# A block of four graph layers on eight cores: the wide activations of the second layer are made turned

## The chip, the cores and the metric

The kernel runs on the 8 cores of one Trainium2 chip. Each core has 16 graphs of its own and all the weights; nothing passes between cores. The time is that of the slowest core, in device microseconds (us).

## What is computed

128 graphs with 128 nodes and 256 features pass through four layers, each followed by a residual add and a layer norm (LN) over the features. Cut to what matters, in float32, for one graph with its adjacency `adj` (n x m):

```python
# layer 0, three graph convolutions
h1 = relu(adj @ (x @ W1) + b1); h2 = relu(adj @ (h1 @ W2) + b2)
x  = LN(x + adj @ (h2 @ W3) + b3)
# layer 1, hypergraph convolution, twice; H = (adj != 0), w = adj[0, :]
Dn = 1 / (H @ w);  Be = 1 / H.sum(0)
K  = H @ diag(Be) @ H.T
h  = relu(Dn[:, None] * (K @ (x @ W1h.T)) + b1h)          # 512 wide
h  = LN(h) * gamma + beta                                 # over the 512
x  = LN(x + (Dn[:, None] * (K @ (h @ W2h.T)) + b2h) + x)
# layer 2, attention-like weights of the nodes (softmax over nodes) times a value
q, k, v = split(x @ W_qkv);  s = sum((q @ k.T / 8) * adj, -1)
x  = LN(x + softmax(s, nodes)[:, None] * v)
# layer 3, two hops with a transition matrix made from exp(leaky_relu(...)) * adj
x  = LN(x + relu(x @ Wk[0] + T @ x @ Wk[1] + T @ T @ x @ Wk[2] + biases))
```

The change touches layer 1, and the first steps of the first graphs.

## The kernel before

A core works through its 16 graphs in 8 pairs (0 to 7); a tile holds both graphs of a pair, 128 nodes or features on the partitions. Every matrix product whose operands matter is made from a leading and a trailing part of each operand: ScalarE (ACT) copies a tile into a type that TensorE takes in one pass (`..._hi`), VectorE (DVE) or GpSimd (POOL) subtracts it from the original (`..._lo`), and `mm3` (L576) issues three matmuls, lines 577 to 579. Products whose stationary side is a plain f32 tile, and transposes against `ident`, are issued directly (L585, L592, L681, L700, L715, L741, L760, L777, L783).

There are no loops over pairs in the program. Each engine and SyncE's DMA queue (SP) has a table, `PE_PLAN`, `ACT_PLAN`, `DVE_PLAN`, `POOL_PLAN`, `SP_PLAN` (L35 to L211), with a due time for each step and each pair; `in_order` (L277) sorts a table's steps by due time and the engine issues them in that order. The due times do nothing else: what makes an engine wait is the semaphores in each step (`after`, L254), and every queue is strictly in order. Steps of different pairs are interleaved freely. The 8 banks of PSUM are handed to TensorE's steps in turn (`take`, L554), so a step waits until the step eight places before it has been read.

Layer 1 of a pair p runs so:

- `incidence`, `edge_inv` (DVE), `weight`, `inc_w` (POOL) make H and the scaled H; `k` (TensorE, L675) makes K and, in a 129th column, the degrees H @ w; ACT copies both into `kdeg` (L879). DVE makes `deg_inv` = 1/degree (L1075 to L1086), a column with one value for each node.
- `kx` (L684): K times x1, out turned (features on the partitions); ACT and DVE split it into `kxT`.
- `widen0`, `widen1` (L690): one graph each, 128 nodes x 512, six matmuls 512 wide; the stationary side is kxT, the moving side the weight.
- `h_pre` (DVE, L1093): times `deg_inv`, plus the bias row, into `h_act`; `relu` (ACT, L890); `stats_h` and `moments_lnh` (DVE) with the mean and variance over the 512, and `root_h` (POOL) with 1/sqrt.
- `turn_h0`, `turn_h1` (L696): four transposes each, 128x128; `hT_hi` (ACT) and `hT_lo` (DVE) split the result.
- `narrow0`, `narrow1` (L703): twelve matmuls 256 wide each, against the centred weight `w2c`; `s` (DVE) multiplies by 1/sqrt and adds a row, `mix0`, `mix1` (L712) multiply by K, and `r1` (DVE, L1121) multiplies by `deg_inv` and adds the residual.

For pairs 0 to 3 the trailing parts `h1_lo` and `h2_lo` of layer 0 are made by DVE, for pairs 4 to 7 by POOL. Six `setup_fill` steps issue three matmuls of `ident` each, four of them ahead of the second `h1`, two after the last product.

Of the kernel before, what the change touches and what calls it, by code (L numbers as in the profile page):

```python
# [25 lines left out]
FILLS = 6  # L26
P = 128
# [9 lines left out]
    "ax": (5.76, 8.51, 11.95, 20.06, 27.14, 36.17, 53.84, 65.03),  # L37
    "setup_fill0": 7.21,
    "setup_fill4": 7.86,
# [3 lines left out]
    "s2": (14.22, 22.33, 28.44, 37.03, 47.62, 57.51, 72.97, 86.54),  # L43
    "setup_w2_sums": 15.63,
    "as2": (17.36, 24.87, 32.12, 43.51, 51.57, 67.03, 83.14, 90.22),
    "s3": (20.93, 29.85, 42.11, 52.44, 60.92, 79.46, 92.57, 120.64),
    "gcn": (24.17, 34.06, 50.87, 59.35, 65.89, 85.84, 100.00, 132.91),
    "kx": (31.25, 41.25, 64.16, 72.11, 87.95, 104.25, 111.58, 142.90),
    "setup_wa": 32.98,
# [12 lines left out]
    "score": (101.14, 114.73, 131.55, 148.92, 155.74, 172.19, 179.45, 187.85),  # L62
# [3 lines left out]
    "s_row": (128.09, 151.41, 165.32, 179.23, 187.63, 194.02, 202.47, 206.38),  # L66
# [6 lines left out]
}  # L73
ACT_PLAN = {
    "adjT_hi": (4.06, 20.58, 30.55, 47.09, 52.76, 66.59, 66.94, 107.80),
    "ax_hi": (7.42, 11.07, 14.43, 23.03, 30.90, 42.81, 54.91, 66.10),
# [11 lines left out]
    "kx_hi": (34.34, 42.32, 65.23, 73.18, 89.02, 105.32, 114.06, 143.97),  # L88
# [5 lines left out]
    "setup_hops": 59.62,  # L94
    "setup_w_qkv": 62.44,
# [4 lines left out]
    "setup_w_s": 102.91,  # L100
# [1326 lines left out]
```

## Time and profile before

| | us |
|---|---|
| three runs | 225.67, 225.92, 227.47; median 225.92 |
| the profiled execution, its time | 225.47 |
| its span on the slowest core, from first to last instruction | 223.7 |
| spans of the eight cores | 222.6 to 223.7 |
| TensorE busy; DVE; ACT; POOL | 215.3; 161.5; 145.2; 124.0 |

So 1.8 us of the profiled execution lie around its span. In the rows, PE is TensorE's matmuls and PEld its weight loads. A busy PE is not a full PE: matmuls are pipelined, so one that is shown for 280 ns can be followed by the next after 117 ns; it is the distances between starts that add up to the time. A plain f32 matmul shows as two instructions (x8 for four matmuls), a transpose as one.

### The profile page before, as it was taken

The page shows a single profiled execution, that of the slowest core. Times are in us where ns is not written, and L with a number is a line of the kernel's source. Part 1 is how long each engine was busy: PE and PEld are TensorE (multiplying, and loading weights), DVE is VectorE, ACT ScalarE, POOL GpSimd, SP SyncE. Part 2 cuts the span into 40 slices and gives each one's busy share as a digit, 9 for nine tenths or more (in the row PEclk, how much of TensorE's full clock was granted, in tenths as well). Part 3 has the DMA queues.
Part 4 walks back from the last instruction along what each step waited for, and adds up shares of the span by engine and source line. Part 5 has one row for each costly group of instructions (what it writes and reads, how often), then busy time and mean ns, then how long its engine had stood idle before and what let it go on. Part 6 is the DMA issues. An engine that isn't in the chain of part 4 may idle for free.

```text
span 223.7 us, 5137 instructions; the slowest of 8 cores (222.6 to 223.7 us)
## 1 busy us (share of the span) xinstructions
PE 215.3 (96%) x1592; PEld 204.9 (92%) x1592; DVE 161.5 (72%) x513; ACT 145.2 (65%) x339; POOL 124.0 (55%) x227
## 2 busy tenths in 40 slices
PE   7899999999999999999999999999999999999990
PEld 7897999999999999999999999999999999998980
DVE  0444548479565769759899877967879788996894
ACT  3347678677498458565758656755668588786740
POOL 2113576994985979874544793560375616254433
PEclk9999999999999999999999999999999999999998
DMA  4979448010000000000000000000000010011112
GB/s 109 234 208 293 95 121 254 14 47 0 3 0 0 4 0 0 4 0 0 0 4 1 3 0 0 4 1 0 3 0 23 29 47 0 4 48 48 50 47 94
DMA packets 9022, 10.03 MB, mean 45 GB/s; under 512 B 930, under 2 KB 7588, under 8 KB 8996
## 3 DMA queue, kind: packets, MB, share of 16 engines
q1 hardware_dynamic: 8996, 9.71, 15.4%
q8 instruction: 13, 0.21, 0.4%
q14 instruction: 13, 0.11, 0.2%
HBM read 7.61 MB, written 2.10 MB: 43 GB/s over the span
## 4 chain that ended last, share of the span: by engine, by line
PE 83%; issue 5%; DVE 4%; DMA 3%; POOL 2%; SPq 1%; ACT 0%; POOLq 0%; DVEq 0%
PE bank L577 19%; PE bank L578 18%; PE bank L579 18%; PE bank L592 9%; PE bank L700 3%; PE bank L715 3%; DMA x_in<-in_x 3%; PE bank L585 3%; PE bank L783 2%; PE bank L681 2%; PE bank L777 2%; PE bank L733 1%; DVE x L1164 1%; PE bank L615 1%; PE bank L741 1%
## 5 line engine op out<-in xcount | busy, mean ns | idle before, releaser
L1320 POOL TENSOR_SCALAR ln_var_eps<-ln_mean_var 128x2 f32<-128x2 f32 x31 | 7.1, 230 | 42.4 <-DVE ln_mean_var L1022 41.8
L838 ACT ACTIVATE x<-x,ln_shift,ln_rstd 128x256 f32<-128x256 f32 x48 | 26.3, 598 | 6.6 <-POOL ln_shift L1328 6.5
L1323 POOL TENSOR_TENSOR ln_rstd<-ln_var_eps,neg_half 128x2 f32<-128x2 f32 x31 | 22.3, 719 | 2.6
L577 PE MATMUL bank<-w_hop_hi,x3T_hi 128*128 128x256 f32 x64 | 19.0, 296 | 0.4 <-DVE x3T_lo L1030 0.4
L577 PE MATMUL bank<-w2c_hi,hT_hi 128*128 128x256 f32 x64 | 18.9, 296 | 0.0
L579 PE MATMUL bank<-w_hop_hi,x3T_lo 128*128 128x256 f32 x64 | 18.0, 281 | 0.0
L1016 DVE BATCH_NORM_STATS2 ln_stats<-x 128x6 f32<-128x256 f32 x48 | 17.8, 413 | 0.2
L578 PE MATMUL bank<-w_hop_lo,x3T_hi 128*128 128x256 f32 x64 | 17.9, 280 | 0.0
L579 PE MATMUL bank<-w2c_hi,hT_lo 128*128 128x256 f32 x64 | 17.9, 279 | 0.0
L578 PE MATMUL bank<-w2c_lo,hT_hi 128*128 128x256 f32 x64 | 17.9, 279 | 0.0
L1099 DVE SCALAR_TENSOR_TENSOR h_act<-bank,deg_inv,hyp_b_row 128x512 f32<-128x512 f32 x16 | 11.9, 742 | 7.6 <-issue 5.9
L577 PE MATMUL bank<-hyp_w1T_hi,kxT_hi 128*128 128x512 f32 x32 | 13.5, 422 | 0.0
L810 ACT ACTIVATE hT_hi<-bank 128x512 fp32r<-128x512 f32 x16 | 9.5, 592 | 5.6 <-PE bank L700 5.4
L577 PEld LDWEIGHTS bank<-w_hop_hi,x3T_hi 128*128 128x128 f32 x64 | 12.1, 189 | 0.9 <-issue 0.8
L579 PE MATMUL bank<-hyp_w1T_hi,kxT_lo 128*128 128x512 f32 x32 | 12.6, 395 | 0.0
L578 PE MATMUL bank<-hyp_w1T_lo,kxT_hi 128*128 128x512 f32 x32 | 12.6, 395 | 0.0
L1118 DVE SCALAR_TENSOR_TENSOR h_w<-bank,lnh_rstd,hyp_shift 128x256 f32<-128x256 f32 x16 | 7.5, 477 | 6.5 <-PE bank L579 6.2
L1344 POOL TENSOR_TENSOR alphaT<-e_exp,adjT 128x256 f32<-128x256 f32 x8 | 6.4, 799 | 10.5 <-ACT e_exp L947 10.5
L578 PEld LDWEIGHTS bank<-w_hop_lo,x3T_hi 128*128 128x128 f32 x64 | 12.1, 189 | 0.1
L577 PEld LDWEIGHTS bank<-w2c_hi,hT_hi 128*128 128x128 f32 x64 | 12.1, 189 | 0.1
L578 PEld LDWEIGHTS bank<-w2c_lo,hT_hi 128*128 128x128 f32 x64 | 12.1, 189 | 0.1
L579 PEld LDWEIGHTS bank<-w2c_hi,hT_lo 128*128 128x128 f32 x64 | 12.0, 188 | 0.0
(180 smaller groups left out, 830.1 us busy)
## 6 DMA issues: line engine op xcount, KB each, us to landing
x_in<-in_x SPq DMA_DIRECT2D x8, 256.0 KB, 4.3
out<-y SPq DMA_DIRECT2D x7, 256.0 KB, 2.2
adjT<-in_adjT SPq DMA_DIRECT2D x8, 128.0 KB, 7.0
x<-in_w SPq DMA_DIRECT2D x3, 256.0 KB, 6.9
qkv<-in_w_hop SPq DMA_DIRECT2D x2, 384.0 KB, 6.1
y_pair<-in_hyp_w2T SPq DMA_DIRECT2D x1, 512.0 KB, 9.8
h_act<-in_hyp_w1T SPq DMA_DIRECT2D x1, 512.0 KB, 9.4
bk_rows<-in_dif_bk SPq DMA_DIRECT2D x1, 384.0 KB, 4.2
```

Of the source, the lines that this page charges most:

```text
L577: mm(dst, lhsT[0], rhs[0], start=start, stop=False)
L578: mm(dst, lhsT[0], rhs[1], start=False, stop=False)
L579: return mm(dst, lhsT[1], rhs[0], start=False, stop=stop)
L585: last = turn(dst[:, at:at + N], src[:, g, c * P:(c + 1) * P], ident[:])
L592: last = mm(dst[:, at:at + N], src[:, g, c * P:(c + 1) * P], mix[:, g, 0:N], start=True, stop=True)
L810: return nc.scalar.activation(dst, src, ACT.Copy)
L838: nc.scalar.activation(buf[p][:, g, :], buf[p][:, g, :], ACT.Identity, bias=shift[n][p][:, g:g + 1], scale=rstd[n][p][:, g:g + 1]).then_in ...
L1016: v.bn_stats(stats[n][p][:, g, :], src).then_inc(stated[n].sem, 1)
L1099: v.scalar_tensor_tensor(h_act[p][:, g, :], bank_of(f"widen{g}", p)[:, 0:DH], deg_inv[p][:, g:g + 1], hyp_b1_row[:], ALU.mult, ALU.add).th ...
L1118: v.scalar_tensor_tensor(h_w2[p][:, g, :], bank_of(f"narrow{g}", p)[:, 0:F], rstd["lnh"][p][:, g:g + 1], hyp_shift[:], ALU.mult, ALU.add). ...
L1320: gp.tensor_scalar(var_eps[n][p][:], mean_var[n][p][:, :, 1], EPS, None, ALU.add).then_inc(averaged[n].sem, 1)
L1323: gp.tensor_tensor(rstd[n][p][:], var_eps[n][p][:], neg_half[:], ALU.pow).then_inc(rooted[n].sem, 1)
```

## The change

1. `widen` makes the activations turned: the stationary side is now a slice of the weight, the moving side kxT of both graphs, 24 matmuls 256 wide in place of 12 that are 512 wide. The result has the 512 features on the partitions, as `narrow` needs it, so `turn_h` goes. Bias and ReLU are one ACT activation for each of the four slices, straight out of PSUM (bias a column). `h_pre` goes.
2. The factor 1/degree, which in this layout runs along the row, is moved into K: `deg_inv` is written to DRAM and read back to all partitions as a row (`deg_out`, `deg_in`), and POOL multiplies K by it (`kscale`) before `kx`. Since `mix` uses the same K, `r1` is a plain add. For pairs 0 and 1 ACT's queue issues the two DMAs, for the others SP's.
3. The LN of the 512: `sq` (ACT) squares the activations in place once they are split, `q_add` (DVE) adds the four slices in two instructions, `turn_q` (TensorE) makes two transposes, and `q_red` (DVE) sums along the row. The mean comes from `narrow`, which has two more columns of ones (258 wide) and a small instruction for each graph (`neg_m`). POOL's `root_h` has four small instructions in place of two.
4. ax, h1 and s2 of pair 0 work in halves, with a bank and a signal each.
5. `h1_lo` and `h2_lo` of pairs 4 to 7 move from POOL to DVE. `hyp_b1` is loaded as a column (512 separate values) in place of a spread row. Semaphores are merged.
6. All tables are new. `ROWS_BY_PE` is 0, so the code for `score_out`, `s_row_out` and the like is not used.

The diff, cut to its core (the first two numbers of a table's row are pairs 0 and 1):

```diff
 PE_PLAN = {
...
-    "ax": (5.76, 8.51, 11.95, 20.06, 27.14, 36.17, 53.84, 65.03),
-    "h1": (9.46, 12.82, 18.22, 25.74, 34.76, 49.03, 62.76, 74.38),
-    "setup_fill2": 10.87,
-    "k": (11.52, 19.63, 23.74, 28.01, 60.05, 91.08, 101.36, 111.15),
-    "kx": (31.25, 41.25, 64.16, 72.11, 87.95, 104.25, 111.58, 142.90),
-    "widen1": (39.84, 46.22, 70.70, 81.73, 98.17, 112.45, 130.15, 152.93),
-    "turn_h0": (44.38, 62.32, 77.62, 94.84, 105.12, 117.75, 134.04, 159.12),
-    "mix0": (58.92, 75.78, 93.97, 109.42, 122.48, 131.77, 151.63, 170.89),
-    "hop1": (135.88, 160.26, 174.24, 183.61, 190.88, 197.49, 205.51, 208.97),
-    "y0": (139.73, 155.95, 172.84, 176.53, 189.47, 196.08, 202.69, 209.84),
-    "hop2": (145.25, 164.46, 177.93, 186.33, 193.16, 201.61, 208.00, 211.79),
+    "setup_fill2": 5.76,
+    "setup_fill1": 7.00,
+    "setup_fill0": 7.64,
+    "setup_fill4": 8.29,
+    "k": (8.94, 13.28, 17.39, 32.20, 73.20, 81.85, 106.00, 107.73),
+    "ax": (9.38, 12.42, 13.72, 17.83, 36.15, 37.88, 47.71, 58.19),
+    "setup_fill3": 10.24,
+    "h1": (11.01, 15.99, 19.56, 26.10, 38.75, 43.34, 55.92, 68.75),
+    "kx": (46.14, 57.33, 67.02, 80.12, 92.17, 106.87, 125.16, 136.28),
+    "widen1": (52.25, 64.21, 76.44, 90.33, 101.40, 113.27, 130.46, 142.90),
+    "turn_q": (63.29, 72.98, 84.83, 99.78, 111.65, 123.89, 138.56, 157.79),
+    "mix0": (67.88, 77.85, 91.73, 105.13, 118.62, 131.87, 145.38, 167.57),
+    "y0": (127.44, 148.45, 158.22, 177.85, 185.80, 192.41, 197.92, 204.00),
+    "hop1": (135.41, 156.92, 169.58, 179.25, 187.20, 195.43, 199.76, 206.80),
+    "hop2": (144.52, 160.28, 172.86, 182.23, 190.89, 200.63, 202.91, 208.89),
...
 ACT_PLAN = {
...
+    "deg_out": (23.60, 41.12, None, None, None, None, None, None),
+    "deg_in": (33.06, 44.99, None, None, None, None, None, None),
...
 POOL_PLAN = {
...
+    "kscale": (43.56, 55.27, 61.92, 77.79, 90.41, 104.28, 122.56, 134.06),
...
 SP_PLAN = {
...
+    "deg_out": (None, None, 52.77, 61.76, 79.91, 92.77, 113.57, 122.56),
+    "deg_in": (None, None, 56.63, 65.62, 83.78, 96.64, 117.44, 126.43),
...
-                rows_by(bank[:, 0:DH], kxT[p], hyp_w1T, g).then_inc(widen_ps.sem, 1)
-
-            def turn_h(g, p):
-                bank = take(f"turn_h{g}", p)
-                after(pe, relu_sb, p, g + 1)
-                for h in range(HC):
-                    last = turn(bank[:, h * N:(h + 1) * N], h_act[p][:, g, h * P:(h + 1) * P], ident[:])
+                for i in range(HC // 2):
+                    h = half * (HC // 2) + i
+                    for c in range(FC):
+                        last = mm3(bank[:, i * G * N:(i + 1) * G * N], part(hyp_w1T, ALL, c, slice(h * P, (h + 1) * P)),
+                                   part(kxT[p], ALL, c, ALL, ALL), start=(c == 0), stop=(c == FC - 1))
...
+            def turn_q(p):
+                bank = take("turn_q", p)
+                after(pe, squares_added, p)
+                for g in range(G):
+                    last = turn(bank[:, g * N:(g + 1) * N], h_act[p][:, 0, g * N:(g + 1) * N], ident[:])
...
-                    last = mm3(bank[:, 0:F], part(hT[p], ALL, g, h, ALL), part(w2c, ALL, h, ALL),
+                    last = mm3(bank[:, 0:F + 2], part(hT[p], ALL, h, g, ALL), part(w2c, ALL, h, ALL),
...
+            def relu(half, p):
+                after(act, widen_ps, p, half + 1)
+                after(act, q_ps, h_act.before(p))
+                for i in range(HC // 2):
+                    h = half * (HC // 2) + i
+                    last = nc.scalar.activation(h_act[p][:, h, :], bank_of(f"widen{half}", p)[:, i * G * N:(i + 1) * G * N],
+                                                ACT.Relu, bias=hyp_b1_col[:, h:h + 1])
...
+            def square(half, p):
+                after(act, hT_lo, p, half + 1)
+                rows = of_half(h_act[p], half)
+                nc.scalar.activation(rows, rows, ACT.Square).then_inc(squared.sem, 1)
...
+            def deg_out(p):
+                after(act, deg_spread, p - 1)
+                after(act, deg_done, p)
+                act.dma_start(deg_dram[p], deg_inv[p][:], allow_slow_non_contiguous=True).then_inc(deg_spread.sem, 16)
+            def deg_in(p):
+                after(act, deg_spread, p, 16)
+                after(act, k_scaled, deg_row.before(p))
+                act.dma_start(deg_row[p][:].rearrange("p n g -> p (n g)"),
+                              deg_dram[p].rearrange("n g -> (n g)").partition_broadcast(P)).then_inc(deg_spread.sem, 16)
...
+            def add_squares(p):
+                after(dve, squared, p)
+                v.tensor_tensor(h2[:, 0:2, :], h2[:, 0:2, :], h2[:, 2:4, :], ALU.add).then_inc(squares_added.sem, 1)
+                after(dve, squares_added, p, 1)
+                v.tensor_tensor(h2[:, 0, :], h2[:, 0, :], h2[:, 1, :], ALU.add).then_inc(squares_added.sem, 1)
...
+            def k_scale(p):
+                after(pool, deg_spread, p)
+                after(pool, k_sb, p)
+                scaled = kdeg[p][:, :, 0:N]
+                gp.tensor_tensor(scaled, scaled, deg_row[p][:].rearrange("p n g -> p g n"), ALU.mult).then_inc(k_scaled.sem, 1)
```

## Rows read from the trace of the kernel before

**Rows 1.** The page, part 1: busy time, share of the span and instructions of each engine.

```profile
PE 215.3 (96%) x1592; PEld 204.9 (92%) x1592; DVE 161.5 (72%) x513; ACT 145.2 (65%) x339; POOL 124.0 (55%) x227
```

**Rows 2.** The waits of PE: for whom, us in total, times, longest.

```profile
PE bank L592 <- DMA x_in<-in_x: 0.8, 1, 0.8
...
PE bank L577 <- DVE x3T_lo L1030: 0.4, 1, 0.4
```

**Rows 3.** Windows, one stretch of 40 us: busy time of each engine, granted clock, DMA.

```profile
60.00:100.00 40.00, 40.00 (x304) 38.32 (x303) 27.80 (x77) 27.31 (x56) 32.43 (x51) 1.00 0.00 1
```

**Rows 4.** The chain that ended last: start, us, what.

```profile
46.80 0.44 PE bank L700 x4
```

**Rows 5.** Timeline of PE: start, length, line, operation, out<-in, count.

```profile
110.99 0.40 PE L578 MATMUL bank<-hyp_w1T_lo,kxT_hi 128*128 128x512 f32 x1
...
111.93 0.40 PE L579 MATMUL bank<-hyp_w1T_hi,kxT_lo 128*128 128x512 f32 x1
...
203.91 0.28 PE L578 MATMUL bank<-w_s_hop_lo,x3T_hi 128*128 128x258 f32 x1
...
205.11 0.29 PE L579 MATMUL bank<-w_s_hop_hi,x3T_lo 128*128 128x258 f32 x1
...
214.14 0.28 PE L578 MATMUL bank<-w_hop_lo,x3T_hi 128*128 128x256 f32 x1
...
215.31 0.28 PE L579 MATMUL bank<-w_hop_hi,x3T_lo 128*128 128x256 f32 x1
```

**Rows 6.** Timeline of PE, the first 14 us.

```profile
5.52 1.41 PE L571 MATMUL bank<-ident 128*128 128x128 f32 x6
...
6.76 1.06 PE L592 MATMUL bank<-adjT,x_in 128*128 128x128 f32 x8
...
10.84 0.36 PE L577 MATMUL bank<-axT_hi,w_hi 128*128 128x256 f32 x1
...
12.33 0.83 PE L571 MATMUL bank<-ident 128*128 128x128 f32 x6
...
13.00 0.61 PE L681 MATMUL bank<-incT_w,incT 128*128 128x129 f32 x4
```

**Rows 7.** Timeline of PE and DVE, the end.

```profile
213.05 1.13 PE L777 MATMUL bank<-s_y,alphaT 128*128 128x257 f32 x4
...
215.91 1.13 PE L783 MATMUL bank<-hop,alphaT 128*128 128x256 f32 x4 [0.32 <-DVE hop L1190]
...
216.17 0.68 DVE L1197 TENSOR_TENSOR y<-bank,bk_sum 128x512 f32<-128x512 f32 x1
```

**Rows 8.** Groups by line and form: busy, mean ns of one, idle before and releaser.

```profile
L850 ACT ACTIVATE h1T_raw<-bank,vec_cols 128x256 f32<-128x256 f32 x16 | 6.7, 472 | 2.3 <-PE bank L579 2.3
...
L810 ACT ACTIVATE h1T_hi<-h1T_raw 128x512 fp32r<-128x512 f32 x8 | 5.1, 633 | 0.7
...
L700 PE MATMUL bank<-ident,h_act 128*128 128x128 f32 x64 | 9.6, 272 | 0.0
...
L1099 DVE SCALAR_TENSOR_TENSOR h_act<-bank,deg_inv,hyp_b_row 128x512 f32<-128x512 f32 x16 | 11.9, 742 | 7.6 <-issue 5.9 <-PE bank L579 1.6
...
L1016 DVE BATCH_NORM_STATS2 lnh_stats<-h_act 128x6 f32<-128x512 f32 x16 | 10.8, 678 | 1.1 <-ACT h_act L892 1.1
...
L1030 DVE TENSOR_TENSOR h2T_lo<-h2T_raw,h2T_hi 128x512 fp32r<-128x512 f32 x4 | 2.7, 685 | 1.8 <-ACT h2T_hi L810 1.8
...
L1323 POOL TENSOR_TENSOR lnh_rstd<-lnh_var_eps,neg_half 128x2 f32<-128x2 f32 x8 | 5.8, 722 | 0.7
...
L1304 POOL TENSOR_TENSOR incT_w<-incT,edge_inv 128x256 f32<-128x256 f32 x8 | 4.9, 616 | 10.9 <-DVE edge_inv L1073 10.8
```

**Rows 9.** The DMA queue's own waits.

```profile
SPq L517 <- DMA w_rows_dram<-w_rows: 3.1, 1, 3.1
```

**Rows 10.** DMA issues: KB each, median us to landing.

```profile
y_pair<-in_hyp_w2T SPq DMA_DIRECT2D x1, 512.0 KB, 9.8
...
hyp_shift<-w_rows_dram SPq DMA_DIRECT2D x1, 128.0 KB, 3.7
```

More of the change, by code:

```diff
@@ L26 @@
 FILLS = 6
+ROWS_BY_PE = 0
 P = 128
@@ L254, in after @@
 def after(eng, signal, pair, k=None):
-    if pair >= 0:
+    if pair >= signal.first:
         eng.wait_ge(signal.of(pair), signal.at(pair, k))
@@ L475, in graph_block_kernel @@
         setup_read = {"setup_w2_sums": (w2_rows_sb, 1), "setup_wa": (wa_sb, 2)}
-        takes = [use for use in in_order(PE_PLAN) for _ in range(2 if use[0] in ("hop1", "hop2") else 1)]
+        takes = [use for use in in_order(PE_PLAN) for _ in range(2 if use[0] in ("hop1", "hop2") or use in (("ax", 0), ("h1", 0)) else 1)]
         bank_turn = {}
@@ L650, in s2_ @@
                 pe.wait_ge(*lo_made["w2"])
-                after(pe, h1_lo, p)
-                weigh(bank, h1T[p], w2).then_inc(s2_ps.sem, 1)
+                first = p == 0
+                after(pe, h1_lo, p, 1 if first else 2)
+                for at in range(G * FC):
+                    g, c = at // FC, at % FC
+                    if first and at == 1:
+                        after(pe, h1_lo, p, 2)
+                    last = mm3(bank[:, g * F:(g + 1) * F], part(h1T[p], ALL, c, g, ALL), part(w2, ALL, c, ALL),
+                               start=(c == 0), stop=(c == FC - 1))
+                last.then_inc(s2_ps.sem, 1)
             def as2(p):
@@ L841, in ax_hi_ @@
             def ax_hi_(p):
+                after(act, h1_ps, axT.before(p))
+                if p == 0:
+                    for c in range(FC):
+                        after(act, ax_ps, p, c + 1)
+                        copy(axT[p][0][:, c, :, :].rearrange("p g n -> p (g n)"),
+                             bank_of("ax", p, c)[:, 0:G * N]).then_inc(ax_hi.sem, 1)
+                    return
                 after(act, ax_ps, p)
-                after(act, h1_ps, axT.before(p))
-                copy(flat(axT[p][0]), bank_of("ax", p)[:]).then_inc(ax_hi.sem, 1)
+                copy(flat(axT[p][0]), bank_of("ax", p)[:]).then_inc(ax_hi.sem, 2)
             def rectified(p, bank, raw_, hi, col, ps, sb_, hi_sig, used, hi_used):
@@ L853, in rectified @@
                 after(act, sb_, p)
-                copy(flat(hi[p][0]), flat(raw_[p])).then_inc(hi_sig.sem, 1)
+                copy(flat(hi[p][0]), flat(raw_[p])).then_inc(hi_sig.sem, hi_sig.per)
             def h1(p):
                 act.wait_ge(*const_in["vec_cols"])
+                if p == 0:
+                    for c in range(FC):
+                        after(act, h1_ps, p, c + 1)
+                        nc.scalar.activation(h1T_raw[p][:, c, :, :], bank_of("h1", p, c)[:, 0:G * N], ACT.Relu,
+                                             bias=b1_col[:, c:c + 1]).then_inc(h1_sb.sem, 1)
+                        after(act, h1_sb, p, c + 1)
+                        copy(h1T[p][0][:, c, :, :], h1T_raw[p][:, c, :, :]).then_inc(h1_hi.sem, 1)
+                    return
                 rectified(p, bank_of("h1", p), h1T_raw, h1T, b1_col, h1_ps, h1_sb, h1_hi, h1_lo, s2_ps)
@@ L1050, in h1_lo_ @@
             def h1_lo_(p):
+                after(dve, s2_ps, h1T.before(p))
+                for c in range(FC) if p == 0 else ():
+                    after(dve, h1_hi, p, c + 1)
+                    v.tensor_tensor(h1T[p][1][:, c, :, :], h1T_raw[p][:, c, :, :], h1T[p][0][:, c, :, :].bitcast(F32),
+                                    ALU.subtract).then_inc(h1_lo.sem, 1)
+                if p == 0:
+                    return
                 after(dve, h1_hi, p)
-                after(dve, s2_ps, h1T.before(p))
                 trailing(flat(h1T[p][1]), flat(h1T_raw[p]), flat(h1T[p][0]), h1_lo)
@@ L1102, in stats_h, with hT_lo_ @@
-            def stats_h(g, p):
-                after(dve, relu_sb, p, g + 1)
-                measure("lnh", p, g, h_act[p][:, g, :])
-            def hT_lo_(g, p):
-                after(dve, hT_hi, p, g + 1)
-                after(dve, narrow_ps, hT.before(p), g + 1)
-                trailing(hT[p][1][:, g, :, :].rearrange("p h n -> p (h n)"), bank_of(f"turn_h{g}", p)[:],
-                         hT[p][0][:, g, :, :].rearrange("p h n -> p (h n)"), hT_lo)
+            def hT_lo_(half, p):
+                after(dve, hT_hi, p, half + 1)
+                after(dve, narrow_ps, hT.before(p))
+                part = slice(half * (HC // 2), (half + 1) * (HC // 2))
+                trailing(hT[p][1][:, part].rearrange("p h g n -> p (h g n)"), h_act[p][:, part].rearrange("p h n -> p (h n)"),
+                         hT[p][0][:, part].rearrange("p h g n -> p (h g n)"), hT_lo)
@@ L1112, in s_, with mean_off_ @@
+            def mean_off_(g, p):
+                after(dve, narrow_ps, p, g + 1)
+                after(dve, averaged["lnh"], row_mean.before(p), 1)
+                v.tensor_scalar(row_mean[p][:, g:g + 1], bank_of(f"narrow{g}", p)[:, F:F + 1], 1.0 / DH, None,
+                                ALU.mult).then_inc(row_mean_made.sem, 1)
             def s_(g, p):
```

467 lines of the change are left out of this document (277 added, 190 removed), and 143 rows, old and new, of tables (ACT_PLAN, DVE_PLAN, PE_PLAN, POOL_PLAN).

## The prediction, made blind

> **What bounds the kernel now.** I read the busy times first: TensorE 96% of the span, the next engine 72% [rows 1]. A busy share doesn't show that an engine sets the time, so next came its waits: after the start it waits for others only twice, 0.8 us for the x of pair 1 and 0.4 us for a trailing part near the end (and 0.3 us for the last product's operand) [rows 2]. The windows agree: in a stretch of 40 us TensorE is busy for all 40, at full granted clock, while ACT and DVE have 27 and 28 us of work and POOL 32 [rows 3]. The chain that ended last runs through TensorE's own instructions there; each group of four transposes of `turn_h` stands in it with 0.44 us, 16 such groups in all, the first at 46.80 and the last at 167.15 [rows 4]. So what leaves TensorE's stream leaves the time, as long as no wait takes its place; what leaves another engine is worth nothing by itself.
>
> **The stream of TensorE.** The price of a matmul is the distance to the next start, not its shown length.
>
> - `turn_h` goes: 16 groups x 0.44 = -7.0 us [rows 4]. `turn_q` adds two transposes for each pair; at the same 0.44 for four, 8 x 0.22 = +1.8.
> - `widen`: 12 matmuls of 512 columns become 24 of 256. The 512 wide start every (111.93 - 110.99) / 4 = 0.235 us; the 256 wide every (215.31 - 214.14) / 10 = 0.117, with new weights loaded each time as well [rows 5]. 24 x 0.117 = 2.81 against 12 x 0.235 = 2.82: 0. The bounds are -0.3 and +0.5 us over the 8 pairs (3 ns either way for 192 matmuls).
> - `narrow`: 258 columns in place of 256. Matmuls of 258 start every (205.11 - 203.91) / 10 = 0.120 [rows 5], 3 ns more; 24 x 8 x 0.003 = +0.6.
>
> Sum: -7.0 + 1.8 + 0.6 = -4.6 us.
>
> A rule of the Trainium skill would make much more of the first term. TensorE: Matmul & The Clock Gate, section Part 4: PE-mode transpose, gives a 128x128 transpose in a kernel about 275 ns. The trace shows that number too, 272 ns, but as the length of an instruction [rows 8]; four of them take 0.44 us of the stream [rows 4]. By the length the 48 fewer transposes would be 13.1 us, by the distance 5.3. It stands as a rival below.
>
> **The opening.** Now the warm-up ends at 5.52, a fill takes 1.24 until ax of pair 0 starts at 6.76, and h1 of pair 0 starts at 10.84, held by ax of pair 1 ahead of it, which waits for its x (the 0.8 us wait) [rows 2, 6]. In the new order there are four more fills after the first, at (13.00 - 12.33) = 0.67 each [rows 6]: 6.76 + 4 x 0.67 = 9.44. Then k of pair 0 (four instructions of about 128 columns, so 0.44 like four transposes [rows 4]) gives 9.9, and ax, eight such instructions, takes 0.9. Its first half is done at some 10.5; a copy and a subtraction of 256 columns (below the 0.47 us of an ACT activation of that size [rows 8]) let h1 start at about 11.45, 0.6 later than now. Before h1 the old order has done two ax (1.8), the new one ax and k (1.35): +0.45. The fill after h1 (0.67) is gone. Sum +0.6 + 0.45 - 0.67 = +0.4. Bounds: -0.6 (everything ready when the fills end and less lost) and +1.6 (x of pair 0, now the third load instead of the second, is late by the time of one more 256 KB load). That ax is now in halves matters only for this one pair.
>
> **The end.** Now y0 of pair 7 lies between hop1 (213.05) and hop2 (215.91), and TensorE stands from about 215.31 + 0.12 to 215.91, some 0.5 us [rows 5, 7]. In the new order y0 comes before hop1, and what hop2 waits for is the chain sum, reciprocal, two multiply-adds on DVE. Now y0's twelve matmuls begin at 215.31 - 11 x 0.117 = 214.02, so hop1 takes up to 0.97 us, and its multiply-adds come at the earliest a little before hop2 could start; the due times, whose distances elsewhere agree with the trace within 2% (202.3 from the first h1 to the last hop2, 205.1 in the trace [rows 6, 7]), put hop2 2.1 behind hop1. So 1.1 us stand open in place of 0.5: +0.6. In return DVE has no longer to do y0 (0.68 us, from 216.17 to 216.85) behind the last product: its next instruction could start with hop2's first result, about 0.3 earlier: -0.3. The rest of the tail is as it was. Sum +0.3; bounds 0 and +1.
>
> **What must stay hidden.** ACT: four ReLUs of 256 (4 x 0.47) for two of 512 (some 0.63 each), +0.6 a pair, and two squares of 512, +1.3 (0.63 each, the length of such a copy [rows 8]); together +15 us, 145 to 160, 73% of some 220. DVE: `h_pre` and `stats_h` go (2 x 0.74 + 2 x 0.68 = 2.8 a pair), two adds and a reduction come. I take the adds at 0.69 and 0.4, since the first is as long as a subtraction of 512 (0.685 [rows 8]), the reduction at 0.4, small ones 0.5: -0.8 a pair; the eight h1_lo and h2_lo bring 8 x 0.69 = 5.5. It stays near 161. POOL loses those eight and gains `kscale`, near the 0.62 us of a 256 wide product (its operand is read with a stride, so up to twice that) and two small instructions. No engine comes near TensorE.
>
> By latency: between widen1 and mix0 of a pair there is now a chain: ReLU 0.9, copy 0.63, subtraction 0.69, square 0.63, adds 1.1 (at most 1.4), transposes 0.3, reduction 0.4 (at most 0.7), four small instructions on POOL (the root 0.72 [rows 8], at most 2.9 in all), multiply-add 0.5: 6.6 to 8.6 us. In the new order the work of other pairs between them is at least 12.2 us long (pair 1: 77.85 - 64.21 - 1.4). The cover left for in-order queues is 3.6 us or more; without it each microsecond of excess is a microsecond of time. That much of a queue ahead of a step is rare where ACT and DVE are busy for two thirds.
>
> The degrees: 2 KB took 3.1 us to DRAM [rows 9], the spread of rows back 3.7 [rows 10], with issue and `kscale` some 8 to 8.5 us. SP's `deg_out` lies 11.6 us (pair 6) to 18.4 us (pair 3) ahead of `kx`. Behind it on SP stand only the last load of x (4 us ahead of its ax, if deg_out isn't held) and later the stores. On ACT `deg_in` of pair 1 stands 3.9 us behind its deg_out, against 3.1: hidden by 0.8; if the write were slower, ACT would stand and with it the copies of kx and s2 behind it. `kx` of pair 0 comes 15 us later than before, which is no loss: TensorE has layer 0 of the next pairs to do. I cost all this at 0, with 0.3 us for one more wait of the kind seen now.
>
> **Sum.** -4.6 + 0.4 + 0.3 + 0.3 = -3.6. From the profiled 225.47: 221.9 (span 220.1). The median of the runs shown is 225.92, 0.45 above its profiled execution; on that scale it is 222.3. I predict 222.1, between the two.
>
> **The rivals.**
>
> A. The gain is turned into waits. TensorE is now so tightly supplied that 5 us less work lets it run into operands: ACT has 15 us more, and each pair's chain is longer. For it speaks that trailing parts already hold TensorE once near the end, where the last pairs have little of other pairs to fill in [rows 2]; against it the cover of 12.2 us. At 0.25 us a pair, 2 us: 224.1. That is no change by what can be told, 1% of 225.9, or 2.3 us.
>
> B. Slower: the way of the degrees through DRAM. Place: `kscale` ahead of `kx`, POOL and then TensorE in order behind it. It decides once both trips take more than 11.6 - 1.2 = 10.4 us. A large load took 9.8 to land when the queue was full [rows 10]; if 128 separate 8-byte pieces and their spread took that twice, pair 6 would be late by 9.8 + 9.8 + 1.2 - 11.6 = 9.2, and since a late pair shifts all behind it, the time would be about 222 + 8 = 230. Against it: 3.1 and 3.7 us for the like, and the DMA engines stand idle from 60 to 100 us (0.00 of their time [rows 3]).
>
> C. A transpose costs its length: 13.1 - 5.3 = 7.8 us more go, 214.1 on the profiled scale. Rows 4 say no.
>
> D. The change doesn't do what it says for the stream: 256 wide matmuls with weights as stationary side cost more than half a 512. At the upper bound of 0.117 + 0.003 it is 0.5 us; only if a weight load for each 256 columns set the distance (the loads are shown busy for 204.9 us / 1592, or 0.129, in the mean [rows 1], 0.012 more) would 192 of them cost 2.3 us. But the 256 wide ones of rows 5 load weights each time too and keep 0.117, so this stays inside the range.
>
> **Chances.** Forecast (219.8 to 223.6) 0.74, A 0.18, B 0.06, C 0.01, and 0.01 for an opening better than my bound. Faster by over 1% (below 223.6): 0.75; within 1%: 0.18; slower by over 1%: 0.07. The range from 219.8 takes in the lower bounds of opening and widen (-1.0 and -0.3, with the wait of 0.3 left out, and a little more on the side of the median) and reaches into A, to 225.0.
>
> **What would show it.** Right: TensorE's stream from the first h1 to the last hop2 205.1 - 4.6 (the stream) - 0.7 (the fill) + 0.4 (k behind and ax of pair 1) + 0.6 (the open end) + 0.3 (a wait) or so, near 201; TensorE busy for all of every window of 40 us; widen's matmuls 0.117 apart; h1 of pair 0 at 11.2 to 11.7; the two waits at the end not above 1.5 us. Wrong: a wait of TensorE on POOL's `kdeg` (B), on `hT_lo`, `h_w` or the squares (A), or an h1 of pair 0 later than 12.5 because x of pair 0 lands late.

## The result and the profile after

The changed kernel takes 240.3 us, the kernel before 225.9 beside it: a ratio of 1.060, interval 1.051 to 1.069. (240.3 is the median of four executions, one of which, 254.4 us, fell in a slower state of the chip and is left out of the ratio; the other three took 238.9 to 241.2.) The forecast was 222.1, so sign and size are both wrong. The spans of the cores in the profiled execution say at once that this isn't a matter of the instruction stream alone, which is the same on all of them:

```profile
core 0: 237.8 us, clock 0.971
...
core 4: 230.1 us, clock 0.975
core 5: 221.2 us, clock 0.991
```

Core 5 comes within 1.1 us of what was predicted (a span of 220.1), core 0 takes 16.6 us longer with the same instructions. Core 5 is the exception: in the two other executions behind the ratio no span is below 233.8. The two are read side by side. First the page of core 0, its busy times and the slices of TensorE and its clock; before, TensorE was busy 96% of the span [rows 1].

```profile
PE 214.8 (90%) x1640; PEld 207.5 (87%) x1640; DVE 166.1 (70%) x523; ACT 158.8 (67%) x374; POOL 131.2 (55%) x244
...
PE   7999999952999998989999969979999999999960
...
PEclk9999999995699999999999999999999999999996
```

There is a hole at a fifth of the span, and the clock falls there. On core 5 TensorE is busy 211.1 us, 4.2 less than before; core 0 has 3.7 us more than core 5, which the clock explains in part, as shown below.

```profile
PE 211.1 (95%) x1640; PEld 205.2 (93%) x1640; DVE 164.9 (75%) x523; ACT 158.6 (72%) x374; POOL 133.5 (60%) x244
```

The waits of TensorE on core 0 (for whom, us in total, times, longest), to be held against [rows 2]:

```profile
PE bank L637 <- ACT s L879: 7.3, 1, 7.3
PE bank L637 <- issue: 4.8, 3, 2.3
PE bank L866 <- POOL neg_half L1404: 1.5, 1, 1.5
PE bank L852 <- DVE hop L1337: 1.0, 1, 1.0
PE bank L784 <- DVE h_w L1259: 0.7, 1, 0.7
PE bank L622 <- DVE h1T_lo L1148: 0.6, 1, 0.6
```

Core 5 has of these the start (1.5), the 1.0 of the end and 0.6 at L784, and both have 0.2 more; the first two lines are missing on core 5. L637 is the line of both `kx` and `as2`. The 7.3 us is `as2` of a later pair, waiting for ACT's copy of s2; the 4.8 us are three `kx`, for which the profile names nobody. Why ACT was late is in its timeline, core 0 (start, length, line, operation; in brackets the idle time ahead of it and what ended it):

```profile
42.35 0.36 ACTq L1028 DMA_DIRECT2D deg_dram<-deg_inv  x1
...
45.49 0.60 ACT L879 ACTIVATE s_hi<-bank 128x512 fp32r<-128x512 f32 x1
55.46 0.33 ACTq L1033 DMA_DIRECT2D deg_row<-deg_dram  x1
55.91 0.84 ACT L927 ACTIVATE h1T_raw<-bank,vec_cols 128x256 f32<-128x256 f32 x2 [9.82 <-DMA deg_dram<-deg_inv]
...
57.40 0.58 ACT L879 ACTIVATE s<-bank 128x512 f32<-128x512 f32 x1
```

ACT issues the write of pair 1's degrees at 42.35 and next has to issue their spread, which waits for the write. The write takes 13.1 us, so ACT stands for 9.8, and the copies queued behind it stand as well. On core 5 the same stretch:

```profile
41.62 0.33 ACTq L1028 DMA_DIRECT2D deg_dram<-deg_inv  x1
...
47.26 0.33 ACTq L1033 DMA_DIRECT2D deg_row<-deg_dram  x1
47.71 0.84 ACT L927 ACTIVATE h1T_raw<-bank,vec_cols 128x256 f32<-128x256 f32 x2 [2.40 <-DMA deg_dram<-deg_inv]
```

There the write takes 5.6 us and ACT stands 2.4, and TensorE has no wait from it. The second pair of lines that differ are the landings (KB each, median us), core 0 first, then core 5; the nearest of before was 3.7 [rows 10]:

```profile
deg_row<-deg_dram SPq DMA_DIRECT2D x6, 128.0 KB, 10.1
...
deg_dram<-deg_inv SPq DMA_DIRECT2D x6, 1.0 KB, 3.0
```

```profile
deg_row<-deg_dram SPq DMA_DIRECT2D x6, 128.0 KB, 4.5
...
deg_dram<-deg_inv SPq DMA_DIRECT2D x6, 1.0 KB, 3.4
```

The row of degrees is thus late for POOL's product, and the product for `kx`. What TensorE waited for on core 0, POOL and DVE say (their waits):

```profile
POOL kdeg L1478 <- DMA deg_row<-deg_dram: 11.0, 4, 4.1
```

```profile
DVE y_pair L1117 <- DMA hyp_shift<-w_rows_dram: 8.1, 1, 8.1
```

The second line is a bystander: the spread of the w2 rows, which the kernel before had too, lands late beside the degrees' traffic and holds DVE for 8.1 us in the same hole. Which of these queues holds TensorE differs from core to core. On cores 1, 3, 4 and 7 it is `as2` behind ACT, as on core 0 (7.8, 3.5, 5.7 and 5.5 us). On core 6 it is DVE, held by the w2 rows, and on core 2 the load of x of pair 7, which stands behind SP's waits for the degrees (TensorE's waits, core 6, then core 2):

```profile
PE bank L622 <- DVE h1T_lo L1148: 6.8, 1, 6.8
```

```profile
PE bank L685 <- DMA x_in<-in_x: 7.6, 1, 7.6
```

Last, windows of core 0 (us, busy us of PE, PEld, DVE, ACT and POOL, granted clock, DMA share, GB/s), where before a busy stretch had 1.00 [rows 3]:

```profile
50.00:60.00 10.00, 2.67 (x17) 2.51 (x16) 3.85 (x17) 3.79 (x8) 1.18 (x3) 0.66 0.41 36
60.00:70.00 10.00, 10.00 (x74) 10.00 (x74) 5.15 (x9) 8.32 (x17) 8.14 (x8) 0.83 0.17 29
```

TensorE is idle for most of 50 to 60, and its granted clock falls to the lower of its two levels, 1.2 GHz. It comes back only during the next window, at 63.4. Matmuls of 256 columns start 0.21 us apart after the hole, against 0.117 at 2.4 GHz [rows 5]; TensorE's timeline on core 0:

```profile
60.61 0.41 PE L622 MATMUL bank<-w_hi,h1T_hi 128*128 128x256 f32 x1
60.82 0.41 PE L623 MATMUL bank<-w_lo,h1T_hi 128*128 128x256 f32 x1
```

So the 16.6 us between the two cores are, from their waits, 7.3 + 4.8 + 0.6 and 0.1 more at L784, 12.8. Of the other 3.8 the lower clock is 2.5: the steps from 58.13 to 63.38 take 5.25 us, and the same kinds of step take 2.8 at the higher clock (0.81 for such an `as2`, 1.51 for twelve such matmuls, 4 x 0.117 for the rest; core 0, from 65.79 on). The last 1.3 were not followed to one place. (By the mean clocks the clock would be 237.8 x 0.029 - 221.2 x 0.009 = 4.9; some of that falls on idle time and costs nothing.)

### The profile page after: what moved, and what is told of

The parts are those of the page before. It is cut to its first block and busy times, and to the rows that moved or that the text cites. A ratio compares the mean times of both kernels' runs of the same rounds, so it can differ in the third digit from the quotient of the medians.

```text
span 237.8 us, 5334 instructions; the slowest of 8 cores (221.2 to 237.8 us)
## 1 busy us (share of the span) xinstructions
PE 214.8 (90%) x1640; PEld 207.5 (87%) x1640; DVE 166.1 (70%) x523; ACT 158.8 (67%) x374; POOL 131.2 (55%) x244
## 5 line engine op out<-in xcount | busy, mean ns | idle before, releaser
L622 PE MATMUL bank<-w2c_hi,hT_hi 128*128 128x258 f32 x64 | 19.0, 296 | 0.0
L622 PE MATMUL bank<-kxT_hi,hyp_w1T_hi 128*128 128x256 f32 x64 | 18.5, 289 | 0.0
L981 ACT ACTIVATE h_act<-bank,hyp_b_col 128x256 f32<-128x256 f32 x32 | 13.4, 471 | 7.5 <-PE bank L624 4.6
L623 PE MATMUL bank<-w2c_lo,hT_hi 128*128 128x258 f32 x64 | 18.2, 284 | 0.0
L624 PE MATMUL bank<-w2c_hi,hT_lo 128*128 128x258 f32 x64 | 18.1, 283 | 0.0
L623 PE MATMUL bank<-kxT_lo,hyp_w1T_hi 128*128 128x256 f32 x64 | 18.0, 282 | 0.0
L624 PE MATMUL bank<-kxT_hi,hyp_w1T_lo 128*128 128x256 f32 x64 | 18.0, 281 | 0.0
L1148 DVE TENSOR_TENSOR hT_lo<-h_act,hT_hi 128x512 fp32r<-128x512 f32 x16 | 12.2, 768 | 5.7 <-ACT hT_hi L879 5.7
L637 PE MATMUL bank<-adjT,s 128*128 128x128 f32 x64 | 9.5, 296 | 7.3 <-ACT s L879 7.3
L637 PEld LDWEIGHTS bank<-adjT,s 128*128 128x128 f32 x64 | 8.7, 208 | 7.6 <-issue 7.5
L1440 POOL TENSOR_TENSOR x<-x_in,b_b_rows 128x512 f32<-128x512 f32 x8 | 10.4, 1300 | 8.1 <-DMA b_b_rows<-in_hyp_b 5.4
L637 PE MATMUL bank<-kdeg,x 128*128 128x128 f32 x64 | 8.7, 279 | 4.8 <-issue 4.8
L637 PEld LDWEIGHTS bank<-kdeg,x 128*128 128x128 f32 x64 | 7.9, 191 | 5.9 <-issue 5.8
## 6 DMA issues: line engine op xcount, KB each, us to landing
deg_row<-deg_dram SPq DMA_DIRECT2D x6, 128.0 KB, 10.1
```

Source lines behind the costliest of these rows:

```text
L622: mm(dst, lhsT[0], rhs[0], start=start, stop=False)
L623: mm(dst, lhsT[0], rhs[1], start=False, stop=False)
L624: return mm(dst, lhsT[1], rhs[0], start=False, stop=stop)
L637: last = mm(dst[:, at:at + N], src[:, g, c * P:(c + 1) * P], mix[:, g, 0:N], start=True, stop=True)
L981: last = nc.scalar.activation(h_act[p][:, h, :], bank_of(f"widen{half}", p)[:, i * G * N:(i + 1) * G * N], ACT.Relu, bias=hyp_b1_col[:, h: ...
L1148: v.tensor_tensor(dst, src, hi.bitcast(F32), ALU.subtract).then_inc(done.sem, 1 if done.per == 1 or done is hT_lo else 2)
```

## The experiments

The theory after this reading, H: the way of the degrees through DRAM is slow and holds in-order queues; the rest of the change gives what was predicted. Against it: R, the turned layout's own chains hold TensorE; and later, questions about which part of that way is slow.

### Without the way through DRAM

`rows_pe`: the row of 1/degree is made by TensorE, two transposes of a column that is read 128 times, and DVE multiplies K by it from PSUM.

```diff
+            def turn_d(p):
+                bank = take("turn_d", p)
+                after(pe, deg_done, p)
+                for g in range(G):
+                    last = turn(bank[:, g * N:(g + 1) * N], deg_inv[p][:, g:g + 1].to_broadcast([P, P]), ident[:])
+            def d_scale(p):
+                v.tensor_tensor(scaled, scaled, bank_of("turn_d", p)[:, 0:G * N].rearrange(...), ALU.mult)
```

> The row of 1/degree is made by TensorE for all eight pairs (two transposes of the broadcast column into PSUM, DVE multiplies K), and no degree goes through DRAM. If the way of the degrees through DRAM is the whole loss (held queue or slow landings alike): the blind sum of 221.9 plus 8 x 0.22 for the transposes and some 0.3 for DVE, 224 us. If the stream of TensorE itself is slower than I summed it, or ACT's added work holds it: above 227, with waits spread over all pairs.

227.9 us, ratio 1.010 (1.008 to 1.011), spans of all cores 224.6 to 226.0 and the clock back at 0.99. Twelve of the fourteen us are gone, the two that stay are more than expected. Above 227 was the mark of the other explanation; but the waits aren't spread over all pairs (besides the start and the end, the longest are 0.9, 0.4 and 0.4 us), and `no_deg` below decides it.

`rows_pe01`: the same for pairs 0 and 1 alone, so nothing of it is left on ACT's queue.

> Only pairs 0 and 1, whose two DMAs stood on ACT's queue, get their row from TensorE; pairs 2 to 7 go through DRAM on SP's queue as in the changed kernel. Theory H (the loss is ACT held by deg_in of pair 1): 222.5 to 223.5. Theory L (each spread of a row lands after some 10 us and kx of the later pairs waits for it): 228 or more, with POOL waiting for deg_row by 5 us or more in all and TensorE waiting at kx.

229.8, ratio 1.019 (1.015 to 1.022). On the slowest core TensorE waits 3.9 us in three `kx`, those of the pairs whose rows still come by SP; over the eight cores it is 2.4 to 5.5 us. It looked as if ACT's queue accounted for the large part and the late rows for the rest; the next run shows that this is too simple.

`rows_sp`: the two DMAs of pairs 0 and 1 moved from ACT's queue to SP's, at the same due times.

> The DMAs of pairs 0 and 1 are issued by SP's queue at the same due times; ACT issues none. Theory H: 223 to 225, ACT no longer waits for the write, and what is left is kscale of pair 1 late by a few us. Theory L, or a write that is slow because the loads of w2 rows and biases share the engines: kx of pair 1 is late by 5 us or more and the time stays above 230.

240.8, ratio 1.068 (1.064 to 1.072): no better. ACT isn't held, but now the load of x of pair 7 stands behind the wait on SP:

```profile
PE bank L683 <- DMA x_in<-in_x: 8.7, 1, 8.7
PE bank L635 <- issue: 3.9, 3, 1.8
```

"ACT's queue" was thus too narrow a cause; any in-order queue with something needed behind the wait does it.

`no_deg`: neither DMAs nor product; K stays unscaled (this part of the computation is left out).

> K is left unscaled: the two DMAs of each pair, the wait for them and the product on POOL are all left out (the degree itself is still computed and its column waited for). Theory (the loss is the way of the degrees through DRAM, the turned layout itself gives what was predicted): 222 to 223.5 us, all spans between 219.5 and 222, mean granted clock 0.99, TensorE's waits for kx under 0.5 us each. Rival (the turned layout's own chain widen, ReLU, halves, narrow holds TensorE where the padded kernel did not show it): 225.5 or more, with waits at narrow or mix.

223.65 beside 226.57, ratio 0.985 (0.980 to 0.991); spans 219.8 to 221.9, clock 0.99. On the scale of the runs before the change that is 0.985 x 225.92 = 222.6. H stands and R falls: everything else in the change together (without POOL's product, which is left out here too) is worth 1.5%, where 1.7% was forecast. TensorE's waits are those of core 5 above:

```profile
PE bank L868 <- POOL neg_half L1393: 1.5, 1, 1.5
PE bank L854 <- DVE hop L1326: 1.0, 1, 1.0
PE bank L786 <- DVE h_w L1248: 0.6, 1, 0.6
PE bank L623 <- DVE h1T_lo L1138: 0.3, 1, 0.3
```

`deg_added`: the kernel before with this one part added: degrees written and spread, the rows read by nobody.

```diff
+    "deg_out": (34.00, 43.60, None, None, None, None, None, None),   # ACT
+    "deg_in": (43.40, 47.50, None, None, None, None, None, None),
+    "deg_out": (None, None, 63.04, 75.67, 92.77, 105.16, 119.62, 144.18),   # SP
+    "deg_in": (None, None, 66.84, 79.47, 96.57, 108.96, 123.42, 147.98),
```

> The kernel before, with one part of the change alone: each pair's degrees written to DRAM and spread over 128 partitions (pairs 0 and 1 by ACT's queue, 2 to 7 by SP's), with nobody reading the rows. Theory: ACT stands up to 10 us at pair 1's spread and the w2 rows' spread lands late, TensorE waits 4 to 10 us near 50 to 60 us: 231 to 237 us. Rival (the row's readers, POOL and kx, make the loss, not the queues): within 1 per cent of before, 226 to 228.

234.5, ratio 1.037 (1.033 to 1.041). With no reader at all, ACT stands for both DMAs (its waits on the slowest core), and the clock of that core falls to 0.972:

```profile
ACT s_hi L827 <- DMA deg_row<-deg_dram: 4.3, 1, 4.3
ACT s L827 <- DMA deg_dram<-deg_inv: 4.1, 1, 4.1
```

Undoing the part takes the ratio from 1.060 to 0.985, adding it to the kernel before puts 3.7% on. Both say that this part alone makes a kernel slower. The price of adding is half as large: no `kx` waits for a row here, and the due times are others, and how the difference splits between the two isn't shown.

### Earlier in the queue

`early_two`: two semaphores in place of one, so that pair 1's write can leave 9 us earlier on ACT.

> Only change to the changed kernel: two semaphores for the rows in place of one, so that ACT's queue can issue the write of pair 1 at a due time of 32.0 in place of 41.1, and its spread at 40.5 in place of 45.0. Theory (an in-order queue is held by a landing, and pair 1's row is late by it): the wait of kx of pair 1 falls from 7.3 us to under 1.5 us, the granted clock stays up, 229 to 231 us as with rows of pairs 0 and 1 by TensorE, the rest being pairs 2, 4 and 6. Rival (the landing only grows with what is in flight): the wait stays at 5 us or more, 236 or more.

240.4, ratio 1.056 (1.048 to 1.065); a miss. (The 7.3 us that the expectation gives to `kx` of pair 1 belonged to `as2`, as shown above.) The wait of 7.3 us for ACT is gone, but `kx` waits 6.6 us in two on core 2, SP waits 10.1 us for the write of the w2 rows there, and DVE, held behind the w2 spread, holds TensorE for 3.3:

```profile
PE bank L667 <- issue: 6.6, 2, 3.6
PE bank L652 <- DVE h1T_lo L1178: 3.3, 1, 3.3
```

`early_mix`: as early_two, rows of pairs 4 to 6 by TensorE, and the writes of 2, 3 and 7 earlier on SP.

> As early_two, and the writes of pairs 2, 3 and 7 on SP's queue 4, 11 and 2 us earlier, the rows of pairs 4, 5 and 6 by TensorE (two transposes and a product on DVE each). Theory: every row is there when kx wants it, three pairs pay 0.3 us each on TensorE: 224 to 225.5 us, below the kernel before. Rival (the small slips seen with all rows by TensorE come from DVE's and ACT's load, not from the transposes): 226.5 to 228.

236.3, ratio 1.042 (1.036 to 1.047); the second miss. TensorE waits 3.7 to 7.1 us for x of pair 7, which is behind SP's waits, on the eight cores. Two attempts at a better place both moved the hold to another step.

### Why the way is slow

The kernels `const_row` and `stale_row` and the three with probes were run once each, so their times have no interval.

`const_row`: the spread reads a weight's row of 1 KB in place of the row just written (K is scaled by wrong numbers). Writes, waits and readers stay.

> The changed kernel, but deg_in spreads a row of the weights (the same 1 KB to 128 partitions) in place of the KB that deg_out has just written; K is scaled with wrong factors. If the spreads are slow because they read what was just written: landing near 4 us on every core and few waits of POOL. If they are slow because 128 packets read one KB of DRAM on every core at once: landing stays near 10 us on the slow cores.

227.9, spans 221.9 to 226.3; SP's spreads land in 3.7 us on core 0 (median), against 10.1. Twelve us of the kernel's time hang on what is read, not on the number of readers. The landings are less clear than this median: on core 1 two spreads of the weight's row took 9.0 us, and over the five cores whose landings the profile has, SP's spreads took 2.8 to 9.0.

`stale_row`: the spread reads the row that the pair before it wrote.

> Each pair's row is written to a DRAM tensor of its own as before, but the spread reads the row that the pair before it wrote some 10 us or more earlier (K is scaled by another pair's degrees). If the slow spread comes from reading what was written a few us ago: landing about 4 us as with the constant row, time 227 to 229. If it comes from where the internal tensors lie in DRAM, or from being read by 128 partitions at once: landing about 10 us, time 238 to 241.

239.3, but the landings split: SP's spreads, core 0, have a median of 3.9 us, while ACT's two, of which pair 0 still reads its own new row, take 8.5, and the write and the spread of the w2 rows beside them are as late as in the changed kernel (SP stands 6.6 to 8.3 us for the one, DVE 9.8 us on core 5 for the other). The expectation tied time and landing together; they came apart.

`rows_pe6`: rows of six pairs by TensorE, those of 3 and 7 by SP.

> Rows of pairs 0, 1, 2, 4, 5, 6 by TensorE at the early places; pairs 3 and 7 through DRAM on SP's queue, pair 3's spread issued behind its write at once, pair 7's 12 us after it. If a spread is slow because what it reads was written just before: pair 3 lands in 8 to 10 us, pair 7 in about 4. If it is slow because eight cores or other transfers are in the way at that time: both alike. Time: as with early places less 0.6 us of transposes.

226.1, ratio 1.001 (0.998 to 1.004). Both spreads land alike, on core 0 in 10.7 and 10.4 us. But the due time made no pause: SP had nothing else to do, and sent the second spread as soon as its write had landed. More telling is that the first spread left at 53.4 to 59.5 us on the different cores and landed at 63.9 to 65.2 on all of them. That led to the three kernels with spreads of different kinds on SP's idle queue, into a tile that nobody reads, each waited for.

> Rows by TensorE at the early places, and on SP's idle queue spreads into a tile that nobody reads, each waited for: after pair 2's degree a write, the row spread at once, spread again, a weight's row; after pair 4's a quarter (32 partitions) of the old row, then all of it; after pair 5's the weight's row, the old row; after pair 6's the row written as eight copies, 16 partitions reading each; after pair 7's the old row. If what was written just before is slow: first spread 8 to 10 us, every later one 4. If the internal tensor is slow whenever eight cores read it: every spread of it by 128 partitions 8 to 10 us, the weight's 4, the quarter 3 to 4. If 128 readers of one KB are slow: the copies land in 4 to 5 us, the quarter too. Time: as rows_pe_early within 1 per cent.

> The same spreads in another order: the weight's row first, then a write and the row at once; after pair 4's degree the old row, then a quarter; after pair 5's the eight copies; after pair 6's the weight's row, a new write, the row at once; after pair 7's a quarter. The same durations by kind as in probes1 for whichever explanation holds; if they go by place in time and not by kind, other transfers in flight set them.

> Rows by TensorE; on SP's idle queue a write after pair 2's degree, its spread only after pair 5's (some 40 us later), then a new write, whose spread waits for pair 6's degree (some 18 us later), then a write, its spread at once, and the spread again. If only a spread on the heels of its write is slow: 3 to 4.5 us, 3 to 4.5 us, then 5 to 10 us at once and 3 to 4.5 us again. If the first spread after any write is slow: 5 to 10 us in the first two also.

probes1, SP's timeline on core 1: write, the row spread twice (the second at 66.1), the weight's row, a quarter, the old row.

```profile
53.03 0.46 SPq L544 DMA_DIRECT2D probe_dram<-deg_inv  x1
56.98 9.48 SPq L551 DMA_DIRECT2D probe_row<-probe_dram  x2
69.49 0.33 SPq L554 DMA_DIRECT2D probe_row<-in_gcn_b  x1
82.91 0.32 SPq L557 DMA_DIRECT2D probe_row<-probe_dram  x1
84.63 0.32 SPq L551 DMA_DIRECT2D probe_row<-probe_dram  x1
```

Since each waits for the one before, the distances are the landings. Spread at once: 9.1 us; the same row again 3.3; the weight's row 2.9; a quarter 1.7; the old row 3.1. Over the eight cores the first spread takes 4.2 to 9.1, but from the write's issue to the spread's landing it is 12.0 to 13.4 on every one: where the write lands late the spread is quick. In the changed kernel core 0 has the same sum, 12.8 to 13.5 for SP's six pairs (15.1 and 18.6 for the two landings of each of ACT's two), and cores 4 and 5, whose writes leave 0.6 to 17 us ahead of core 0's, have 6.7 to 8.5 for nine of their twelve. probes2, in its other order, gives the same by kind: 2.7 + 10.4 on core 0, 6.9 + 5.7 on core 1 for a write and its spread, 3.4 to 5.1 for the weight's row. Eight copies of the row (probes1, core 0) cost 9.8 us to write and 6.7 to spread: no cure.

probes3 makes the pause. Core 1 again: spread 44 us after its write, a new write, its spread 16 us later, then a write with its spread at once.

```profile
96.97 0.33 SPq L549 DMA_DIRECT2D probe_row<-probe_dram  x1
101.54 0.32 SPq L542 DMA_DIRECT2D probe_dram<-deg_inv  x1
117.92 0.32 SPq L549 DMA_DIRECT2D probe_row<-probe_dram  x1
122.67 0.32 SPq L542 DMA_DIRECT2D probe_dram<-deg_inv  x1
130.36 5.47 SPq L549 DMA_DIRECT2D probe_row<-probe_dram  x2
```

4.6 and 4.8 us from issue to issue after a pause (2.9 to 4.8 over the eight cores), against 12.8 for write and spread together without one (12.2 to 13.5). So a spread right behind its write is slow and the same spread after a pause is not; the place in DRAM, 128 readers of one KB, and eight cores reading an old row at once don't make it slow by themselves.

Why it is slow stays open. That it must be the new row that is read isn't shown: right behind a write, const_row's spreads of the weight's row took up to 9.0 us and stale_row's of an older row up to 7.8, write and spread together up to 12.5 and 12.2. Nor is every fresh write slow to read. In the kernel before, the mean of the w2 rows is spread the moment their write has landed, on eight cores whose writes leave within 1.1 us of each other. It lands in 2.7 to 5.0 us, write and spread together in 5.5 to 9.5:

```profile
w_mean<-w_rows_dram SPq DMA_DIRECT2D x1, 128.0 KB, 2.8
```

That write is two rows of 1 KB, the one of the degrees 128 pieces of 8 bytes. Whether the small pieces are the cause is the rival that no run tests.

The three kernels themselves took 225.2, 224.6 and 225.5 us, so spreads in a queue that nobody waits for cost nothing that one execution each can show.

### Which form is worth having

Rows by TensorE at other places: `rows_pe_early` turns 2.0 and multiplies 2.9 us after the degree, up to 25 us ahead of `rows_pe`; `rows_pe_mid` lies 2 us ahead of it; `rows_ring8` is rows_pe_early with eight buffers for the column; `rows6_ring8` has pairs 3 and 7 through DRAM besides.

> Rows of all pairs by TensorE as before, but turned 2.0 us and multiplied 2.9 us after the degree, up to 26 us earlier than in the first version. Theory (of the 5.5 us between that version and the one with no degrees, 2.4 us is TensorE's transposes and the rest is slips behind products and transposes that stand just ahead of kx): ratio to the kernel before 0.995 to 1.003. Rival (DVE's 3.4 us of products delay other halves wherever they stand): 1.006 to 1.012.

> The same with the product 2 us ahead of its first place and the transposes 3.2 us ahead of kx's scaling time. Between the two others: ratio 1.000 to 1.008; if it is at 1.01, the place does not matter.

> rows_pe_early with eight buffers for the degrees' columns in place of four, so that the degree of pair p no longer waits for the transposes of pair p - 4. One look of the probes with this ring gave 0.1 to 0.4 per cent less than before. Ratio 0.995 to 1.002; the same as before if those looks were chance.

> The same with pairs 3 and 7 through DRAM on SP's queue, where 13 us fit in front of kx: 0.6 us of transposes less on TensorE, and nothing late. Ratio 0.993 to 1.000.

Ratios: early 1.002 (0.999 to 1.004), mid 1.011 (1.007 to 1.015), ring8 0.997 (0.995 to 0.999), rows6_ring8 0.999 (0.996 to 1.001). Two us of lead are worth nothing, a long lead 0.8%. With it TensorE's waits on core 0 fall from 4.5 to 3.7 us; the rest of the gain wasn't followed. The two pairs through DRAM give nothing back. rows_ring8, the fastest that computes everything, is 0.3% below the kernel before and 6% below the changed one: most of the 1.5% that `no_deg` shows is gone again. TensorE is busy 212.4 us there against 210.3 in no_deg (core 0), and DVE has 3.3 us of products; that these are where it went is argued from the sums.

## Why the prediction was wrong

- **The stream of TensorE**, -4.6: borne out to about 1 us, on core 5 and in no_deg. Core 5 goes from its first h1 at 10.97 to its last hop2 at 213.29, 202.3 us against 205.1 before and "near 201" forecast; the surplus of 1.3 was not followed to one term. `widen`'s matmuls start (103.66 - 103.19) / 4 = 0.118 apart on core 5, so the doubt about the 256 wide ones (D) falls away:

```profile
103.19 0.28 PE L623 MATMUL bank<-kxT_lo,hyp_w1T_hi 128*128 128x256 f32 x1
...
103.66 0.28 PE L624 MATMUL bank<-kxT_hi,hyp_w1T_lo 128*128 128x256 f32 x1
```

- **The opening**, +0.4, h1 at 11.45: it is 10.97 on core 5, inside the bounds. The first of the five fills costs 0.67 like the others there, not the 1.24 that was carried over. In no_deg it is 10.42 on core 0 and 11.88 on core 5, where the fills start 0.5 us later and take 4.4 us, on core 0 3.5.
- **The end**, hop2 2.1 behind hop1 with 1.1 us open: 2.00, with a wait of 0.97:

```profile
211.29 1.03 PE L846 MATMUL bank<-s_y,alphaT 128*128 128x257 f32 x4
213.29 1.13 PE L852 MATMUL bank<-hop,alphaT 128*128 128x256 f32 x4 [0.97 <-DVE hop L1337]
```

- **What must stay hidden, by load and by latency**: right but for one short wait. ACT 158.8 (about 160 forecast), DVE 166.1 (161 forecast, 5 us low, without consequence); the chain from widen to mix holds TensorE once, 0.7 us on core 0 and 0.6 on core 5, at L784 (`mix`, for DVE's `h_w`). Rival A, at 2 us over the pairs, did not occur, and C neither.
- **The degrees, "I cost all this at 0"**: this is the step that failed. The two trips were priced from one write of 3.1 us [rows 9] and one spread of 3.7 [rows 10]. On core 0 SP's writes indeed took 3.0 in the median and the spread behind them 10.1. (The 3.1 was what SP waited; from the issue of that write to SP's next issue it was 3.5.) The write and the spread of [rows 9, 10] were a fresh row read back on eight cores at once too, so they looked like the right instance. They differed in form, two rows of 1 KB in place of 128 pieces of 8 bytes, and whether that is why they were quick is open. The bound that was written down as large, 9.8 us for a landing, was the ordinary value of the spread, and it should have been the term and not only the rival's.
- **"Hidden by 0.8; if the write were slower, ACT would stand and with it the copies of kx and s2 behind it"**: the mechanism was named and not priced. The write took 13.1 us where 3.9 were free. It cost 7.3 us on TensorE and 2.5 more by the lower clock after it.
- **Rival B**, decided at 10.4 us for both trips, price 230: the right rival, too small a price. Both trips took 12.8 to 13.5, so `kx` was late, 4.8 us in three. But it had neither the queue held (7.3) nor the lower clock (2.5), and it got 6 in 100. That one core of eight came out near the forecast was luck of that execution.

A page of the Trainium skill would have misled in the same direction. DMA: Bandwidth & Descriptors, section Anatomy of one DMA — SWDGE (gpsimd) path, fits a DMA as some 2.0 us plus its bytes at 436 GB/s; an estimate from it is 2.0 us for the write and 2.3 for the spread, 4.3 for both. It is a fit for DMAs issued by GpSimd, and these were issued by SP and ACT. The traces have 12.8 to 13.5 for SP's pairs on core 0, and the measurement decides. The same section warns that the completion of a write can be surprisingly late when the target is HBM, and with that the traces agree: 2.6 to 13.1 us for 1 KB on core 0.

## What to carry to other kernels

A DMA chain through DRAM on an in-order queue has two prices: the landings, and everything that is queued behind the wait for the first of them. Price a write and the read behind it together, and take one instance of another form, however near it looks, for a lower bound. List what stands behind the waiting instruction on every queue, and put the second DMA where nothing does: the row by TensorE was the only form here that did not move the hold elsewhere. When the cores of one program differ by several per cent with the same instructions, compare the best with the worst before anything else: the good core suggests what the change is worth, the bad one where it went, and a kernel without the suspected part confirms it.

## What the runs showed of the hardware

- 1 KB written to DRAM in 128 pieces and spread over 128 partitions as soon as it has landed: 12.0 to 13.5 us from the write's issue to the spread's landing on all cores of probes1 and probes3 and on core 0 of the changed kernel, however it is split (2.7 + 10.4 or 6.9 + 5.7). The same row 16 us or more after the write: 2.9 to 4.8 us. It isn't always so long: 6.7 to 8.5 us mostly on cores 4 and 5 of the changed kernel, which ran ahead of the rest, and 8.4 to 9.6 on core 0 of deg_added, one of four that ran behind the other four. Why, and what part the other cores and the small pieces have in it, these runs don't settle; a kernel with one core alone wasn't tried.
- Traffic of this kind delays bystanders: SP stood for the write of the w2 rows 0.8 to 2.5 us in no_deg and rows_pe and 5.8 to 7.8 in the changed kernel, up to 10.1 in early_two.
- A hole of 7.3 us in TensorE's work costs more than itself: 256 wide matmuls 0.21 us apart after it, against 0.117, until 63.4 us, and a granted clock of 0.83 over the ten us from 60 on; 2.5 us in all on core 0.
